# Two portions of value products a group instead of three, with another order of the projections and transposes

### What is the reference?

```python
def attention(X):                      # X: normalised, (32, 512, 256); 16 heads of 16
    q, k, v = (einsum('hkd,bsd->bhsk', w, X) for w in (q_w, k_w, v_w))
    scores = einsum('bhqk,bhsk->bhqs', q, k) * d_k ** -0.5
    scores = where(tril(ones((S, S))), scores, -inf)
    return einsum('hdv,bhsv->bsd', o_w, einsum('bhqs,bhsk->bhqk', softmax(scores), v))

def channel_mix(x):                    # x: normalised
    x_prev = concatenate([zeros((B, 1, C)), x[:, :-1, :]], axis=1)
    xr = mu_r * x + (1.0 - mu_r) * x_prev
    xk = mu_k * x + (1.0 - mu_k) * x_prev
    return sigmoid(xr @ W_r) * (square(relu(xk @ W_k)) @ W_v)

xn = layernorm(x)
return x + attention(xn) + channel_mix(xn)
```

### What was edited?

The value products of a group are issued in two portions (steps 0 and 1 of the group, then steps 2 to 4) where there were three. Six buffers hold the exponentials instead of four. The tables of work are rewritten: one projection in each step without a portion, with projections also beside portions in steps 13 and 18, the transposes of x and of the attention output in steps with a portion, the "s" transposes a step later, and x transposed at step 8. Each slot's PSUM bank is written out by hand. The low part of the squares moves from VectorE to GpSimd. The normalised attention output has a tile of its own (o_rows), and x is loaded earlier, with a semaphore for each of its two buffers. ScalarE's table, cut here, follows TensorE's.

```diff
-    NPB = 4
+    NPB = 6
...
-    LOTS = [(g * GS + a, g * GS + z) for g in range(GROUPS) for a, z in ((0, 2), (2, 4), (4, 5))]
+    LOTS = [(g * GS + a, g * GS + z) for g in range(GROUPS) for a, z in ((0, 2), (2, 5))]
     NL = len(LOTS)
     LAG = 2
     lot_of = [n for n, (a, z) in enumerate(LOTS) for _ in range(a, z)]

     PE_WORK = {
-        0: [("s", 1, 0), ("k", 1, 1)],
-        1: [("v", 0, 1)],
-        2: [("kf", 0, 1)],
+        0: [("v", 0, 1)],
+        1: [("s", 1, 0)],
+        2: [("v", 1, 1)],
         3: [("ot", 0, -1), ("ot", 1, -1)],
-        4: [("v", 1, 1)],
-        5: [("s", 2, 0), ("ot", 2, -1), ("ot", 3, -1)],
-        6: [("kf", 1, 1)],
-        7: [("oc", 0, -1), ("oc", 1, -1)],
-        9: [("r", 0, 1)],
-        10: [("s", 3, 0), ("op", 0, -1)],
-        11: [("r", 1, 1)],
-        12: [("wv", 0, 1)],
-        13: [("xT", 0, 2), ("xT", 1, 2)],
-        14: [("wv", 1, 1)],
-        15: [("s", 0, 1)],
-        16: [("op", 1, -1)],
-        17: [("q", 0, 2)],
-        18: [("q", 1, 2)],
+        4: [("kf", 0, 1)],
+        5: [("kf", 1, 1)],
+        6: [("s", 2, 0), ("ot", 2, -1), ("ot", 3, -1)],
+        7: [("r", 0, 1)],
+        8: [("xT", 0, 2), ("xT", 1, 2)],
+        9: [("r", 1, 1)],
+        10: [("wv", 0, 1)],
+        11: [("s", 3, 0), ("oc", 0, -1), ("oc", 1, -1)],
+        12: [("wv", 1, 1)],
+        13: [("q", 0, 2)],
+        14: [("op", 0, -1)],
+        15: [("op", 1, -1)],
+        16: [("s", 0, 1)],
+        17: [("q", 1, 2)],
+        18: [("k", 0, 2)],
+        19: [("k", 1, 2)],
+    }
...
     DVE_WORK = {
-        0: [("q", 1, 1), ("k", 0, 1)],
-        1: [("k", 1, 1)],
-        2: [("mix_r", 0, 1)],
-        3: [("mix_r", 1, 1)],
+        0: [("k", 1, 1), ("mix_r", 1, 1)],
+        1: [("stats", 0, 2), ("stats", 1, 2)],
+        2: [("stats", 2, 2), ("stats", 3, 2)],
+        3: [("moments", 0, 2), ("moments", 1, 2), ("moments", 2, 2), ("moments", 3, 2), ("ln", 0, 2)],
         4: [("den", 0, -1), ("den", 1, -1), ("ot", 0, -1), ("ot", 1, -1)],
-        5: [("stats", 0, 2), ("stats", 1, 2)],
-        6: [("den", 2, -1), ("den", 3, -1), ("ot", 2, -1), ("ot", 3, -1)],
-        7: [("stats", 2, 2), ("stats", 3, 2)],
-        8: [("moments", 0, 2), ("moments", 1, 2), ("moments", 2, 2), ("moments", 3, 2)],
-        9: [("ln", 0, 2), ("oc", 0, -1), ("oc", 1, -1)],
-        10: [("square", 0, 1)],
-        11: [("square", 1, 1), ("op", 0, -1)],
-        13: [("wv", 0, 1)],
-        15: [("wv", 1, 1)],
-        17: [("op", 1, -1), ("mix_k", 0, 2)],
-        18: [("mix_k", 1, 2)],
-        19: [("q", 0, 2)],
+        7: [("den", 2, -1), ("den", 3, -1), ("ot", 2, -1), ("ot", 3, -1)],
+        11: [("wv", 0, 1)],
+        12: [("oc", 0, -1)],
+        13: [("oc", 1, -1), ("wv", 1, 1)],
+        14: [("q", 0, 2)],
+        15: [("mix_k", 0, 2), ("op", 0, -1)],
+        16: [("op", 1, -1)],
+        17: [("mix_k", 1, 2)],
+        18: [("q", 1, 2)],
+        19: [("k", 0, 2), ("mix_r", 0, 2)],
     }
     POOL_WORK = {
-        0: [("lo_k", 1, 1)],
-        6: [("lo_r", 0, 1)],
-        7: [("lo_r", 1, 1)],
-        8: [("square", 0, 1)],
-        9: [("square", 1, 1)],
-        10: [("rstd", 0, 2), ("rows", 0, 2)],
-        11: [("rows", 1, 2), ("rows", 2, 2)],
-        12: [("rows", 3, 2)],
-        14: [("res", 0, 1), ("res", 1, 1)],
-        15: [("x", 0, 2)],
-        16: [("x", 1, 2), ("d", 0, 2)],
-        17: [("d", 1, 2)],
+        4: [("rstd", 0, 2), ("lo_r", 0, 1)],
+        5: [("lo_r", 1, 1), ("rows", 0, 2)],
+        6: [("rows", 1, 2), ("square", 0, 1)],
+        7: [("rows", 2, 2), ("rows", 3, 2)],
+        8: [("square", 1, 1), ("lo_square", 0, 1)],
+        9: [("lo_square", 1, 1)],
+        11: [("x", 0, 2)],
+        12: [("x", 1, 2)],
+        13: [("d", 0, 2)],
+        14: [("d", 1, 2)],
+        16: [("res", 0, 1), ("res", 1, 1)],
+        17: [("lo_k", 0, 2)],
         18: [("res", 2, 1), ("res", 3, 1)],
-        19: [("lo_k", 0, 2)],
+        19: [("lo_k", 1, 2)],
     }
...
     NR = 3
     SLOTS = [slot for j in range(NS) for slot in PE_WORK.get(j, [])]
-    bank_of = {(kind, m): n % NR for n, (kind, m, _) in enumerate(SLOTS)}
+    bank_of = {
+        ("v", 0): 1, ("s", 1): 0, ("v", 1): 2, ("ot", 0): 1, ("ot", 1): 0, ("kf", 0): 2, ("kf", 1): 1, ("s", 2): 0,
+        ("ot", 2): 2, ("ot", 3): 1, ("r", 0): 0, ("xT", 0): 2, ("xT", 1): 1, ("r", 1): 0, ("wv", 0): 0, ("s", 3): 2,
+        ("oc", 0): 1, ("oc", 1): 0, ("wv", 1): 2, ("q", 0): 1, ("op", 0): 0, ("op", 1): 2, ("s", 0): 0, ("q", 1): 1,
+        ("k", 0): 2, ("k", 1): 0,
+    }
...
+        o_rows = sb("o_rows", [P, TILES, D], f32)
...
-        x_loaded, x_used = sem("x_loaded"), sem("x_used")
+        x_loaded, x_used = [sem(f"x_loaded{p}") for p in range(2)], sem("x_used")
...
-                if has(b + 2) and not (b == -2):
-
-                    sp.wait_ge(rows_ready, TILES * (b + 2))
-                    if has(b):
-                        sp.wait_ge(x_used, TILES * (b + 1))
-                    load_x(b + 2, parity)
...
+                if has(b + 3):
+                    if has(b + 1):
+                        sp.wait_ge(x_used, TILES * (b + 2))
+                    load_x(b + 3, 1 - parity)
...
-                    if has(p - 3):
-                        pool.wait_ge(filled["oc", 1], p - 2)
-                    elif not early(p, 1):
+                    if has(p - 1):
                         pool.wait_ge(filled["xT", 1], p)
...
+                if kind == "lo_square":
+                    pool.wait_ge(act_hi, CH * p + m + 1)
+                    pool.wait_ge(squared, CH * p + m + 1)
+                    nc.gpsimd.tensor_tensor(split_a[:, 1, m, :], mixed[:, m, :], split_a[:, 0, m, :].bitcast(f32),
+                                            ALU.subtract).then_inc(act_split, 1)
...
-                tiles = probs[:, j % NPB, :, :]
+                tiles = probs[:, (NS * b + j) % NPB, :, :]
...
-                    act.wait_ge(lot_done, NL * p + 3 * (m + 1))
+                    act.wait_ge(lot_done, NL * p + 2 * (m + 1))
...
             def exps(b, j):
-                lots_before = lot_of[j - NPB] + 1 if j >= NPB else lot_of[NS + j - NPB] + 1 - NL
-                wait(act, lot_done, NL * b + lots_before)
+
+                turns, at = divmod(NS * b + j - NPB, NS)
+                wait(act, lot_done, NL * turns + lot_of[at] + 1)
                 act.wait_ge(score_filled, NS * b + j + 1)
-                nc.scalar.activation(probs[:, j % NPB, :, :], score[:, :, :], ACT.Exp).then_inc(exp_done, 1)
+                nc.scalar.activation(probs[:, (NS * b + j) % NPB, :, :], score[:, :, :], ACT.Exp).then_inc(exp_done, 1)
...
-                if kind == "square":
-                    dve.wait_ge(act_hi, CH * p + m + 1)
-                    dve.wait_ge(squared, CH * p + m + 1)
-                    nc.vector.tensor_tensor(split_a[:, 1, m, :], mixed[:, m, :], split_a[:, 0, m, :].bitcast(f32),
-                                            ALU.subtract).then_inc(act_split, 1)
...
-                    nc.vector.tensor_tensor(rows[:, m, :].rearrange("p (h d) -> p h d", h=HEADS), per_head[:, :, 0:DH],
+                    nc.vector.tensor_tensor(o_rows[:, m, :].rearrange("p (h d) -> p h d", h=HEADS), per_head[:, :, 0:DH],
...
-                    dve.wait_ge(x_loaded, 16 * (p + 1))
+                    dve.wait_ge(x_loaded[parity], 16 * (p // 2 + 1))
...
-                g = n // 3
-                if n % 3 == 0:
+                g = n // 2
+                if n % 2 == 0:
                     wait(pe, o_copied, GROUPS * b + g)
                 pe.wait_ge(masked, NS * b + end)
                 todo = []
                 for j in range(first, end):
                     kind, pair = STEPS[j]
-                    for part, (at, at_pair, tile) in enumerate(score_parts(kind, pair)):
+                    for at, at_pair, tile in score_parts(kind, pair):
                         for u in range(2):
-                            todo.append((part if kind == 1 else 0, j, u, at, at_pair, tile))
-                todo.sort(key=lambda x: x[0])
-                for _, j, u, at, at_pair, tile in todo:
+                            todo.append((j, u, at, at_pair, tile))
+
+                todo.sort(key=lambda x: (0, 1, 3, 2)[x[4]])
+                for j, u, at, at_pair, tile in todo:
                     quad = (at_pair % 2) * 2 + u
                     head = 4 * g + quad
                     ins = nc.tensor.matmul(attn[32 * quad:32 * quad + VW, tile * P:SEQ],
-                                           v_ones[parity][:, tile, head, :], probs[:, j % NPB, u, at:at + SEQ - tile * P],
+                                           v_ones[parity][:, tile, head, :], probs[:, (NS * b + j) % NPB, u, at:at + SEQ - tile * P],
                                            start=(tile == 0), stop=(tile == 2), skip_group_check=True)
                 ins.then_inc(lot_done, 1)
...
```

(23 more changed lines are left out.)

### What did one profiled run look like?

How to read it: one execution, slowest core, us unless ns; L and a number is a source line. 1 busy time by engine, 2 the same in 40 slices (tenths; PEclk the granted TensorE clock), 3 DMA queues, 4 the chain that set the end, 5 groups by cost and what they waited for, 6 DMA issues and landing times.

```text
span 1832.9 us, 39182 instructions
## 1 busy us (share of the span) xinstructions
PE 1715.6 (94%) x13568; PEld 1122.9 (61%) x13568; DVE 1406.4 (77%) x5195; ACT 1124.8 (61%) x1608; POOL 994.1 (54%) x1518
## 2 busy tenths in 40 slices
PE   4899999999999999999999999999999999999986
PEld 3556666666666666666666666666666666666644
DVE  4778788777888777887777878877878777788761
ACT  3466666666666666666666666666666666666642
POOL 6456555556555556545556655555655555655521
PEclk9899999999999999999999999999999999999986
DMA  4322233321233331233332223332123333123300
GB/s 132 83 53 53 71 93 94 94 78 48 68 89 94 93 90 49 63 79 94 94 94 59 60 71 94 93 94 72 48 69 94 94 93 85 49 67 82 82 13 24
DMA packets 68355, 139.70 MB, mean 76 GB/s; under 512 B 7744, under 2 KB 42688, under 8 KB 68160
## 3 DMA queue, kind: packets, MB, share of 16 engines
q1 hardware_dynamic: 65856, 136.15, 28.9%
q10 hardware_dynamic: 2304, 1.05, 0.2%
HBM read 18.61 MB, written 16.78 MB: 19 GB/s over the span
## 4 chain that ended last, share of the span: by engine, by line
PE 85%; DVE 8%; ACT 4%; POOL 1%; issue 1%; DMA 0%; POOLq 0%; ACTq 0%; DVEq 0%
PE bank L585 39%; PE attn L656 16%; PE top L617 13%; PE score L634 10%; DVE top L546 5%; ACT probs L452 4%; PE bank L699 3%; PE bank L681 2%; DVE split_b L482 1%; DVE split_a L478 1%; DVE maxes L546 1%; PE bank L714 1%; POOL rows L316 0%; DMA x_in<-x 0%; POOL q_stack L380 0%
## 5 line engine op out<-in xcount | busy, mean ns | idle before, releaser
L546 DVE CUSTOM_DVE_ANT_0 top<-top,causal 128x512 f32<-128x512 f32 (+3 forms) x2048 | 949.9, 521 | 370.6 <-PE top L617 368.4
L452 ACT ACTIVATE probs<-score 128x1024 f32<-128x1024 f32 x640 | 658.0, 1028 | 432.7 <-PE attn L656 266.9
L355 POOL TENSOR_SCALAR_AFFINE_SELECT probs<-probs 128x256 f32<-128x256 f32 (+1 forms) x896 | 415.2, 478 | 783.7 <-ACT probs L452 779.5
L617 PE MATMUL top<-k_stack,q_stack 63*128 63x512 f32 (+3 forms) x2048 | 358.9, 377 | 12.7 <-DVE maxes L546 7.1
L656 PE MATMUL attn<-probs,v_ones 128*17 128x512 f32 (+3 forms) x4096 | 355.1, 442 | 1.0 <-POOL probs L355 1.0
L634 PE MATMUL score<-q_stack,k_stack 64*128 64x512 f32 (+3 forms) x2048 | 287.8, 330 | 32.0 <-ACT probs L452 31.9
L617 PEld LDWEIGHTS top<-k_stack,q_stack 63*128 63x128 f32 x2048 | 181.6, 186 | 191.5 <-issue 93.5
L546 DVE DVE_READ_ACCUMULATOR2_ANT maxes<- 128x1 f32 x2048 | 289.4, 141 | 0.0
L634 PEld LDWEIGHTS score<-q_stack,k_stack 64*128 64x128 f32 x2048 | 181.3, 188 | 56.1 <-ACT probs L452 32.4
L656 PEld LDWEIGHTS attn<-probs,v_ones 128*17 128x17 f32 x4096 | 81.5, 96 | 137.0 <-issue 77.7
L585 PE MATMUL bank<-xs,w_q 128*128 128x512 f32 x384 | 109.6, 423 | 9.1 <-POOL xs L320 9.1
(11 more groups left out here) (77 smaller groups left out, 2053.3 us busy)
## 6 DMA issues: line engine op xcount, KB each, us to landing
q_stack<-split_a SPq DMA_DIRECT2D x192, 256.0 KB, 4.5
k_stack<-split_b SPq DMA_DIRECT2D x192, 256.0 KB, 6.2
x_in<-x SPq DMA_DIRECT2D x32, 512.0 KB, 3.7
out<-total SPq DMA_DIRECT2D x32, 512.0 KB, 2.9
q_stack<-shifts ACTq DMA_DIRECT2D x128, 8.0 KB
probs<-wq_t SPq DMA_DIRECT2D x1, 256.0 KB, 4.1
probs<-wk_t SPq DMA_DIRECT2D x1, 256.0 KB, 4.3
probs<-wv_t SPq DMA_DIRECT2D x1, 256.0 KB, 4.1
```

The source lines that it names most:

```text
L355: ins = nc.gpsimd.affine_select(out=view, in_=view, compare_op=ALU.is_ge, fill=0.0, base=0, pattern=[[0, view.shape[1]], [1, P]], channel_ ...
L452: nc.scalar.activation(probs[:, j % NPB, :, :], score[:, :, :], ACT.Exp).then_inc(exp_done, 1)
L546: ins = nc.vector.tensor_tensor_reduce(out=part, in0=part, in1=causal[:, SEQ - keys:SEQ], scale=1.0, scalar=LOWEST, op0=ALU.add, op1=ALU.m ...
L617: ins = nc.tensor.matmul(top[u][:, at:at + keys], qs[rows_of, at_pair, tile * P:(tile + 1) * P], ks[rows_of, at_pair, 0:keys], start=True, ...
```

### How fast was the old version?

| | before |
|---|---|
| time, median of 3 runs | 1827.24 us (1826.17 to 1830.78) |
| profiled execution: time, span | 1834.64 us, 1832.9 us |
| TensorE matmuls (PE) busy | 1715.6 us, 94% of the span |
| VectorE (DVE) busy | 1406.4 us, 77% |
| ScalarE (ACT) busy | 1124.8 us, 61% |
| GpSimd (POOL) busy | 994.1 us, 54% |
| chain that ended last | PE 85%, DVE 8%, ACT 4%, POOL 1% |
| mean granted clock of TensorE | 0.983 |

### Did it help?

Change in run time: -3.7%.

The kernel after takes 1760.43 us (median of 4 runs, 1754.62 to 1767.39) beside 1828.97 us of the kernel before on the same chip: a ratio of 0.963, with a 95% interval of 0.960 to 0.965, or 68.5 us less.

What follows compares the result with a forecast made beforehand. TensorE, busy 94% of the span in a fixed order, bounds the kernel. Ended waits of 69.5 us and 18 us of portions, together 87 us, less 10 us taken back: 1827 - 77 = 1750 us, between 1712 and 1800.

Steps and rivals of the forecast that it cites:

- the score products waited for the exponentials: Score products on TensorE: 31.9 us of waits on ScalarE's exponentials should end with work beside every step's maxima and scores.
- The size of the term: Wait of TensorE's score products on ScalarE's exponentials, put at 31.9 us of the 69.5 us of waits to end.
- The 's' transposes come a step after their last maximum: Transposes of the maxima on TensorE: their 26.3 us wait on VectorE should end by coming a step later.
- the key projection: On TensorE: its 11.3 us wait for the other key projection's bank should end, with banks 2 and 0.
- One portion less a group: Value products on TensorE: each portion costs 0.14 us whatever its size; 128 fewer save 18 us.
- The 10 us taken back for VectorE and GpSimd: Loss allowed for VectorE's mixes and key splits crowding steps 19 and 0, and GpSimd's subtractions ahead of the value projection.
- where VectorE was expected to be behind: Strongest way to slower: VectorE behind by four 0.80 us operations in 32 batches, about 102 us, 1842 us; slower 0.07.
- GpSimd's new subtractions: On GpSimd, ahead of the channel mix's value projection; counted within the 10 us taken back.

### Why was the prediction right in the sum and wrong in part of its causes?

The forecast was 1750 us between 1712 and 1800; 1760 us came. That TensorE sets the time in a fixed order, and that ending its waits is what counts, held. Of the reasons given for the single waits, one stopped a link short and one was wrong.

- The main cause of the gain was not in the prediction: six buffers for the exponentials instead of four. With that number alone changed in the kernel before, it took 1774.9 us instead of 1828.4 us, 53.5 us less, where the whole change gave 68.5 us. The prediction said that the score products waited for the exponentials because steps were too short, and that projections beside them would end it ("Now every step has a projection, two transposed blocks or a long portion beside its maxima and scores, so the score products find their exponentials done"). The step that failed is going no further back than one link: the exponentials were late because ScalarE waited 266.9 us for portions to leave a buffer, a row that stood on the page before as the idle time ahead of L452, the exponentials. Two more buffers ended that wait with no work added to any step. Whether the new order would have ended it with four buffers was not tried.
- A part of the reason was right. With six buffers alone, steps 8 and 9 still began their work 0.48 us late each, waiting for VectorE's reduction of the maxima, behind step 7 with two transposed blocks alone and step 8 with one portion alone: 31 us in all, which are gone in the kernel after.
- The size of the term failed as well. It was taken as the 31.9 us of idle time before the score products. The time between neighbours on TensorE showed about twice that: step 9 lost 1.08 us a batch and step 16 0.77 us against steps of the same form, 59 us in all, of which the six buffers gave back 39 us.
- "The 's' transposes come a step after their last maximum" named the wrong wait. The s transpose of step 0 waited for the PSUM bank of the second query projection. With the banks alone given by hand, at the same step, its wait was gone, and the kernel took 18.0 us less. For the key projection the prediction had the right reason, the bank of the other key projection. Of the 37.6 us of both, 18 came from the banks alone, and a wait of 19.8 us of the key projection stayed as long as it stood in that step.
- One portion less a group was sized well, 18 us forecast and 15 us by the trace after, but it is no term that stands by itself. Put into the old order, with six buffers in both kernels, two portions took 115 us more: step 15 was left with nothing but an s transpose, a portion no longer covered the wait in step 0, which grew from 0.82 to 1.80 us, and in 20 of 31 batches the granted clock fell behind that wait. In the new order, the third portion put back cost 52 us, of which the portions themselves are 15 us.
- The 10 us taken back for VectorE and GpSimd were too few. Steps 1 to 3, where VectorE was expected to be behind, are late by about 0.7 us a batch, 22 us; 0.44 us of it waits for VectorE's maxima in steps 1 and 2, the rest in step 3 for an exponential. The larger loss was not foreseen: the transfer of the first shifts (8 KB, the negated maxima) now starts in the midst of the copies to the query and key stacks, ends 3.8 us later after its issue than others, and holds the scores of step 4, by 1.07 us a batch, 34 us. Sent one step earlier, with the rest of the change as it is, the kernel took 1719.5 us, 41 us less. GpSimd's new subtractions stand in the list of waits with 0.6 us in all.

So the sum came out near because gains that were not seen (the full size of the wait on the exponentials) and a loss that was not seen (the shifts) stood against each other; that is luck. Six buffers and the banks alone, in the old order, took 1758.2 us, as much as the whole change. The portions, the new order, the moved subtraction and the earlier loads are worth something, 39 us (1758.2 to 1719.5), once the shifts come in time; as the change stands, the wait for the shifts eats most of it. How these 39 us divide among them was not tried.

### What carries over to other kernels?

Follow a wait back until an engine had its input and still did not start: there, two more buffers or another bank may do what a rewritten schedule is meant to do, and they can be tried alone. When slots are dealt out to buffers in turn, look at the seam where the turn repeats. When work is moved later, look at what it starts, above all a small transfer on whose landing the critical engine waits.

### What did the runs show of the hardware?

- A transfer of 8 KB from ScalarE's own queue ended 3.5 to 3.8 us later after its issue where another queue's copies kept the sixteen DMA engines busy (DMA share 1.04, beside 0.00 for the next such transfer); no run took the copies away. The Trainium skill, "DMA: Bandwidth & Descriptors", section "Issuing engines are not separate DMA queues", says that transfers from all issuing engines run on the same 16 engines and interleave. The trace fits it, with the delay above.
- A wait of 1.80 us on TensorE, with a granted clock of 1.00 until then, was followed in one batch by a stretch at 0.72, in which a portion took 2.13 us instead of 1.49 us, and in the next batch by none. Over the kernel the two steps around that wait took 9.7 to 10.0 us in 20 batches and 8.4 to 8.5 us in 11. A wait of 0.82 us a batch, in the kernel before, left the clock at 1.00 over 300 to 1600 us. A wait can thus cost more than its own length, here about 1.5 us more in two batches of three.
- A portion of the value products has a price of its own of 0.12 to 0.14 us beside its columns, an estimate from start to start: two portions of 0.98 and 0.56 us became one of 1.42 us. The Trainium skill, "TensorEngine Tiling (Array Packing)", section "Key Properties", says that changing the tiling mode drains TensorE; the portions, on four groups of columns, stand between products of other shapes, so the price agrees with it in kind, but no run here isolates the drain.
